# A decoder layer on one core: setup, context products and the packed self-attention output rewritten

## The edit

- Loads are issued at once, without the wait for `made_steps`. The initial keys and values are loaded from ScalarE's queue; of x, two tiles are loaded first and the rest last. GpSimd makes the identity first of all, and TensorE waits for that alone. The chunk of initial keys (`CH_KI`) comes after w_q's.
- The context's 192 columns are contracted as 96 + 96 rows.
- The chunk for a padded Wo is gone; Wo is transposed with the other three. The loop folds the two halves of the self-attention output into one packed tile, by a mask of rows: ScalarE scales one half, VectorE adds the other, GpSimd makes the high and low parts. The projection has 6 products in place of 12.
- The six value chunks (`CH_VW`) are spread over the first tile of self-attention, on banks 1 to 3; layer norm of the first tiles runs between the chunks before them.

```diff
@@ sync: loads
-        sp.wait_ge(made_steps, 11)
-        sp.dma_start(lastk[1:W, :, :], last_k).then_inc(ld["last"], 16)
         sp.dma_start(ctx_sb[:, :, :], ctx.rearrange("b k d -> k b d")).then_inc(ld["ctx"], 16)
-        sp.dma_start(vinit[W + 1:P, :], last_v.rearrange("w h d -> w (h d)")).then_inc(ld["lastv"], 16)
         sp.dma_start(xq_sb[:, :, :], xq.rearrange("(c p) n -> p c n", p=P)).then_inc(ld["xq"], 16)
-        for t, w, s in ((xk_sb, xk, "xk"), (xv_sb, xv, "xv")):
-            sp.dma_start(t[:, 0, :], w[0:P, :]).then_inc(ld[s], 16)
-            sp.dma_start(t[0:CD - P, 1, :], w[P:CD, :]).then_inc(ld[s], 16)
+        sp.dma_start(xk_sb[:, :, :], xk.rearrange("(c p) n -> p c n", p=CH)).then_inc(ld["xk"], 16)
+        sp.dma_start(xv_sb[:, :, :], xv.rearrange("(c p) n -> p c n", p=CH)).then_inc(ld["xv"], 16)
+        sp.dma_start(X[:, 0:2, :], xf[:, 0:2, :]).then_inc(ld["x"], 16)
         sp.dma_start(xo_sb[:, :, :], xo.rearrange("(c p) n -> p c n", p=P)).then_inc(ld["xo"], 16)
-        sp.dma_start(X[:, :, :], xf).then_inc(ld["x"], 16)
+        sp.dma_start(X[:, 2:NT, :], xf[:, 2:NT, :]).then_inc(ld["x2"], 16)
@@ gpsimd
+        pool.memset(ident[:, :], 0.0).then_inc(ident_made, 1)
+        pool.wait_ge(ident_made, 1)
+        pool.affine_select(out=ident[:, :], ..., pattern=[[-1, P]], channel_multiplier=1).then_inc(ident_made, 1)
...
+            if on[2]:
+                pool.wait_ge(a["of"], C + i - 1)
+                pool.wait_ge(a["op"], C + i - 2)
+                pass_waits(pool)
+                pool.tensor_copy(oth[:, :, :, :], whole[:, :, :, :]).then_inc(a["oh"], 1)
+                pool.wait_ge(a["oh"], C + i - 1)
+                pass_waits(pool)
+                pool.tensor_tensor(otl[:, :, :, :], whole[:, :, :, :], oth[:, :, :, :].bitcast(F32), ALU.subtract).then_inc(a["ol"], 1)
             if on[1]:
                 for s in (1, 2):
                     normalize(s)
@@ tensor: setup
-        pe.wait_ge(made_steps, 14)
+        pe.wait_ge(ident_made, 2)
         pe.wait_ge(ld["w4"], 64)
...
-                    pe.matmul(o, w_sb[:, 0, at:at + P], cT[:, 0, :], start=True, stop=False)
-                    last = pe.matmul(o, w_sb[0:CD - P, 1, at:at + P], cT[0:CD - P, 1, :], start=False, stop=True)
+                    for half in range(2):
+                        last = pe.matmul(o, w_sb[:, half, at:at + P], cT[:, half, :], start=half == 0, stop=half == 1)
...
-        pe.wait_ge(p_act, CHUNKS)
-        pe.wait_ge(p_dve, CHUNKS)
-        pe.wait_ge(made, 3)
-        pe.wait_ge(v_made, 2)
@@ tensor: self_attention, filling is the first body, first the second
+            if filling:
+                value_products(1)      # after the projections
...
+            if filling:
+                value_products(2)      # after the queries are stacked
+                value_products(3)
+            output(0)
             if on[2]:
-                pe.wait_ge(a["oh"], C + i - 1)
                 pe.wait_ge(a["ol"], C + i - 1)
                 pe.wait_ge(a["x1"], C + i - 2)
-                for g in range(2):
-                    for e in range(2):
-                        last = split_product(pe, self_m, (oth[:, 2 * g + e, ...], otl[:, 2 * g + e, ...]),
-                                             (WOh[:, 2 * g + e, :], WOl[:, 2 * g + e, :]), g + e == 0, g + e == 2)
+                for g in range(DC):
+                    last = split_product(pe, self_m, [m[:, g, :, :].rearrange("p b n -> p (b n)") for m in (oth, otl)],
+                                         (WTh[:, g, 3 * D:4 * D], WTl[:, g, 3 * D:4 * D]), g == 0, g == 1)
                 last.then_inc(a["op"], 1)
-            output(0)
...
+            if filling:
+                value_products(4)      # after the keys are stacked
+                value_products(5)
@@ tensor: start of the loop
         turned(0)
+        value_products(0)
@@ scalar
-        act.wait_ge(made_steps, 14)
+        act.wait_ge(last_made, 3)
+        act.dma_start(lastk[1:W, :, :], last_k).then_inc(ld["last"], 16)
+        act.dma_start(vinit[W + 1:P, :], last_v.rearrange("w h d -> w (h d)")).then_inc(ld["lastv"], 16)
         act.wait_ge(ld["last"], 16)
...
-                copy(oth[...].rearrange("p c b n -> p b c n"), self_o.rearrange("p (b c n) -> p b c n", b=2, c=4)).then_inc(a["oh"], 1)
+                nc.scalar.activation(of0[...], self_o.rearrange("p (c e n) -> p e c n", c=4, e=2)[:, 0, :, :],
+                                     ACT.Copy, scale=owner[:, 0:1]).then_inc(a["of0"], 1)
@@ vector
-                less_high(otl[...], self_o..., oth[...]).then_inc(a["ol"], 1)
+                dve.scalar_tensor_tensor(whole[...], self_o.rearrange("p (c e n) -> p e c n", c=4, e=2)[:, 1, :, :],
+                                         owner[:, 1:2], of0[...], ALU.mult, ALU.add).then_inc(a["of"], 1)
```

More of the change, by code:

```diff
@@ L159, in decoder_layer, with values_of @@
     K = idle.place("K", [P, PAIRS, 4, HB], F32R)
+    VZ = P + 2 * CK + P
+    VB_LOW = 2
+    VB = [idle.place("VBa", [P, VB_LOW, B, VZ], F32)]
+    def values_of(p):
+        return (VB[0], p) if p < VB_LOW else (VB[1], p - VB_LOW)
     V0 = [reg.place(f"V0_{i}", [P, D], F32) for i in range(2)]
@@ L268, in pass_waits @@
         eng.sem_inc(passed, 1)
-    ld = {n: sem("ld_" + n) for n in ("x", "w4", "ctx", "last", "lastv", "xq", "xk", "xv", "xo",
+    ld = {n: sem("ld_" + n) for n in ("x", "x2", "w4", "ctx", "last", "lastv", "xq", "xk", "xv", "xo",
                                       "small", "biases")}
     made = sem("made")
+    ident_made, last_made = sem("ident_made"), sem("last_made")
     made_steps = sem("made_steps")
@@ L310, in decoder_layer, with chunks_gone, chunks_gone_from @@
     block = block_ctx.__enter__()
-    CH_WT, CH_WO, CH_CT, CH_KI, CH_WQ, CH_K, CH_V, CH_A, CH_VW = 0, 2, 3, 4, 5, 7, 9, 11, 19
-    CHUNKS = 25
+    CH_WT, CH_CT, CH_WQ, CH_KI, CH_K, CH_V, CH_A, CH_VW = 0, 2, 3, 5, 6, 8, 10, 18
+    CHUNKS = 24
+    BANK_OF = [n % 4 for n in range(CH_VW)] + [1 + n % 3 for n in range(CHUNKS - CH_VW)]
+    def chunks_gone(n):
+        return max([m + 1 for m in range(n) if BANK_OF[m] == BANK_OF[n]], default=0)
+    def chunks_gone_from(bank):
+        return max(m + 1 for m in range(CHUNKS) if BANK_OF[m] == bank)
     HALF = FL // 2
@@ L439, in _ @@
         did(pool.memset(qs[:, :, :], 0.0))
[L440 to L443, removed]
+        did(pool.memset(rows16[:, :], 1.0))
+        did(pool.memset(zeros[:, :], 0.0))
         pool.wait_ge(made_steps, steps)
[L446 to L448 removed]
+        did(pool.affine_select(out=identb[:, :], in_=identb[:, :], compare_op=ALU.not_equal, fill=1.0,
+                               base=0, pattern=[[-1, P]], channel_multiplier=1))
         did(pool.affine_select(out=before[:, :], in_=before[:, :], compare_op=ALU.is_gt, fill=0.0,
@@ L665, in _ @@
             ps = begins(CH_WT + ch)
-            for n in range(3):
+            for n in range(4):
                 for r in range(DC):
@@ L670, in _ @@
             last.then_inc(p_pe, 1)
[L671 to L677, removed]
         pe.wait_ge(ld["ctx"], 16)
@@ L680, in _ @@
         for b in range(B):
[L681 to L689, removed]
+            for half in range(2):
+                last = pe.transpose(ps[0:CH, half, b * CK:(b + 1) * CK], ctx_sb[:, b, half * CH:(half + 1) * CH], ident[0:CK, 0:CK])
         last.then_inc(p_pe, 1)
@@ L698, in _ @@
             last.then_inc(p_pe, 1)
+        pe.wait_ge(ks_dup, 1)
+        pe.wait_ge(ks_lo, 1)
+        ps = begins(CH_KI)
+        for p in range(H // 2):
+            last = pe.transpose(ps[:, p // 4, p % 4 * W:(p % 4 + 1) * W],
+                                ks[0:W, 2 * p:2 * p + 2, :].rearrange("p h k -> p (h k)"), ident[0:W, 0:W])
+        last.then_inc(p_pe, 1)
         pe.wait_ge(p_act, CH_CT + 1)
@@ L723, in _, with value_products @@
         pe.wait_ge(p_dve, CH_V + 2)
-        for n, (b, c0) in enumerate(VW_CH):
+        def value_products(n):
+            b, c0 = VW_CH[n]
             ps = begins(CH_VW + n)
@@ L760, in self_attention @@
         def self_attention(i, par, on, starts=0):
+            filling, first = (type(i) is int and i == n for n in range(2))
             def scores(s):
@@ L769, in scores @@
                         pe.wait_ge(a_k0, starts + 1)
+                if first and s == 0:
+                    pe.wait_ge(p_act, CH_VW + 4)
+                    pe.wait_ge(p_dve, CH_VW + 4)
+                    pe.wait_ge(made, 3)
+                    pe.wait_ge(v_made, 2)
                 pe.wait_ge(a["exp"], n - 1)
@@ L781, in transposed @@
             def transposed(s):
+                if first and s == 0:
+                    pe.wait_ge(p_act, CHUNKS)
+                    pe.wait_ge(p_dve, CHUNKS)
                 t = i - 1 if s >= 0 else i - 2
@@ L804, in output @@
                 values = (V1 if s >= 2 else V0)[q]
+                at = (s % 2 * 2 + s // 2) * P
                 for j in range(4):
                     p = 4 * (s % 2) + j
```

(86 more changed lines are left out.)

136 lines of the change are left out of this document (74 added, 62 removed).

## The program it belongs to

```python
# x (2,1024,256), ctx (2,77,192)
x = x + attn(layernorm(x))      # 16 heads of 16, window of 64 keys, 63 initial keys and values
x = x + xattn(layernorm(x))     # 16 heads of 64 over the 77 context rows
x = x + ffn(layernorm(x))       # shared FFN plus top 2 of 8 experts

# attn:  q, k, v = x @ Wq.T, x @ Wk.T, x @ Wv.T ; softmax over the window ; out @ Wo.T
# xattn: q = x @ w_q ; k = ctx @ w_k ; v = ctx @ w_v
#        softmax(q k' / 8) v @ w_out + b_out
```

## Baseline

| | before |
|---|---|
| median of 3 runs | 866.91 us |
| the profiled execution: its own time, its span | 878.16 us, 876.4 us |
| granted TensorE clock, mean | 0.953 |
| busy: PE, DVE, ACT, POOL | 88%, 60%, 52%, 42% of the span |
| Wq, Wk, Wv, Wo loads issued | 0.79, 1.30, 1.81, 2.32 us |
| chain that ended last | PE 49%, DVE 17%, issue 12%, ACT 11% |

### Profiler output for the unedited kernel

The page is one execution under the profiler, slowest core; times in us unless marked ns, Lnnn a source line. Parts: engine busy times, 40 slices in busy tenths (PEclk is TensorE's granted clock), DMA queues, the critical chain, the costliest instruction groups (busy, mean ns, idle before and its releaser), DMA issues.

```text
span 876.4 us, 18391 instructions
## 1 busy us (share of the span) xinstructions
PE 772.5 (88%) x5662; PEld 689.2 (79%) x5693; DVE 523.3 (60%) x1187; ACT 452.9 (52%) x1600; POOL 370.6 (42%) x364
## 2 busy tenths in 40 slices
PE   3996799999999769999998898999999999997278
PEld 3685687887878558888888797998999999986177
DVE  5145588887887347899996445555445545541056
ACT  2142577887888548777675354433343434332043
POOL 4001244344444235577784691189716600006700
PEclk9997799999999879999999899999999999999579
DMA  5604012212222100000031242156623311112311
GB/s 159 171 1 144 35 63 97 96 49 97 98 73 71 61 7 2 13 24 24 30 126 45 96 145 67 36 169 210 198 84 120 114 42 36 43 36 85 105 47 60
DMA packets 47644, 69.65 MB, mean 79 GB/s; under 512 B 5005, under 2 KB 39333, under 8 KB 47589
## 3 DMA queue, kind: packets, MB, share of 16 engines
q1 hardware_dynamic: 37413, 39.71, 13.9%
q0 software_dynamic: 8576, 29.10, 10.4%
q10 hardware_dynamic: 1600, 0.15, 0.1%
HBM read 40.76 MB, written 28.18 MB: 79 GB/s over the span
## 4 chain that ended last, share of the span: by engine, by line
PE 49%; DVE 17%; issue 12%; ACT 11%; DMA 1%; POOL 0%; DVEq 0%; ACTq 0%; SPq 0%
PE PQ L260 11%; PE PQ L262 11%; PE PQ L261 10%; ACT prob L1132 4%; PE PQ L1019 4%; ACT prob L1194 3%; DVE ptl L1295 2%; PE PQ L955 2%; PE PQ L957 2%; PE PQ L956 2%; PE PQ L789 2%; DVE negm L1402 2%; PE PQ L777 1%; DVE negm L1515 1%; PE PQ L807 1%
## 5 line engine op out<-in xcount | busy, mean ns | idle before, releaser
L260 PE MATMUL PQ<-wts,hth 128*128 128x256 f32 x424 | 124.1, 293 | 5.0 <-DVE htl L1295 4.5
L262 PE MATMUL PQ<-wts,htl 128*128 128x256 f32 x424 | 119.6, 282 | 0.0
L261 PE MATMUL PQ<-wts,hth 128*128 128x256 f32 x424 | 119.2, 281 | 0.0
L1132 ACT ACTIVATE prob<-PQ,negm 128x128 f32<-128x128 f32 x256 | 90.5, 368 | 22.2 <-DVE negm L1402 21.7
L1194 ACT ACTIVATE prob<-PQ,negm 128x77 f32<-128x77 f32 x256 | 79.3, 348 | 40.1 <-DVE negm L1515 40.1
L1295 DVE TENSOR_TENSOR htl<-PQ,hth 128x512 fp32r<-128x512 f32 x106 | 68.8, 687 | 50.4 <-ACT hth L1062 50.3
L1062 ACT ACTIVATE hth<-PQ 128x512 fp32r<-128x512 f32 x106 | 58.6, 598 | 76.9 <-PE PQ L1019 76.9
L260 PEld LDWEIGHTS PQ<-wts,hth 128*128 128x128 f32 x424 | 80.5, 190 | 7.3 <-issue 3.7
L261 PEld LDWEIGHTS PQ<-wts,hth 128*128 128x128 f32 x424 | 80.9, 191 | 0.0
L262 PEld LDWEIGHTS PQ<-wts,htl 128*128 128x128 f32 x424 | 80.6, 190 | 0.0
L1265 ACT ACTIVATE hact<-PQ 128x512 f32<-128x512 f32 x74 | 44.4, 600 | 67.2 <-DVE PQ L1678 62.5
(11 more groups left out here) (237 smaller groups left out, 2349.7 us busy)
## 6 DMA issues: line engine op xcount, KB each, us to landing
slots<-zeros SPq DMA_DIRECT2D x16, 1024.0 KB, 4.3
raw<-in_L_ffn_exp_w_dram POOLq DMA_DIRECT2D x16, 1024.0 KB, 6.0
xf_sb<-slots SPq DMA_DIRECT2D x39, 128.0 KB, 2.0
slots<-y_sb SPq DMA_DIRECT2D x37, 128.0 KB, 1.7
b_all<-in_L_ffn_exp_b_dram POOLq DMA_DIRECT2D x6, 512.0 KB, 4.5
X<-in_x_dram SPq DMA_DIRECT2D x1, 2048.0 KB, 18.4
raw<-in_L_ffn_shared_w_dram SPq DMA_DIRECT2D x2, 1024.0 KB, 6.7
out_dram<-X SPq DMA_DIRECT2D x16, 128.0 KB
```

Of the source, the lines that this page charges most:

```text
L260: pe.matmul(o, lh, rh, start=start, stop=False)
L261: pe.matmul(o, lh, rl, start=False, stop=False)
L262: return pe.matmul(o, ll, rh, start=False, stop=stop)
L1132: last = nc.scalar.activation(prob[s][:, j, :], self_s[:, s % 2, j * P:(j + 1) * P], ACT.Exp, bias=negm[:, q, u:u + 1], accum_out=den[:, q ...
```

## Expected

TensorE was taken to pace the setup, the chain through ScalarE and VectorE the loop. Gains of 5 + 16 + 9 + 4 = 34 us gave 833 us, 8 in 10 between 820 and 847.

## On the chip

The kernel now needs 3.3% less time.

The kernel after takes 843.68 us (median of 10 runs, 838.79 to 851.47). The kernel before took 877.03 us in the 10 runs measured with it (865.85 to 880.97), so it is faster by 33.4 us by the medians; the ratio is 0.9669, 95% interval 0.9614 to 0.9724, which is 24 to 34 us of the 877. That ratio leaves out the executions that a comparison counts as disturbed, which in this kernel before are some of the longer ones, so it shows a little less than the medians do.

What follows compares the result with a forecast made beforehand.

Steps and rivals of the forecast that it cites:

- the term for the path from the value products to the first scores: Setup, value products to first scores: interleaving cuts 34.6 us to near 26 (14.8 + about 8 + some 3), 9 us gained.
- the term for the packed output: Sixteen self-attention tiles: projection falls from 12 products to 6; 0.25 us a tile counted, 4 us gained.
- The earlier start: Start of setup: identity first without its wait, one transposed chunk fewer, loads issued earlier; TensorE starts near 8 us, 5 us gained.
- The context products: 32 context products in setup: two equal halves of 96 rows avoid the price of alternating row shapes, 16 us gained.
- The way to slower: Sixteen tiles: GpSimd's split delays its normalizations by over 2 us each; at 2.5 us each, 877 us; slower given 0.03.

## Review

### Why the prediction was right in direction and, in part by luck, in the sum, and where it failed

The main cause of the faster kernel is in the setup, ahead of 57 us. In the two traces the first scores of self-attention come 38.2 us earlier, of 40.2 us in all. The largest part is the contraction of the context as 96 + 96 rows: its 32 products take 8.5 us after and took 25.9 us before. With it alone the kernel before took 860.4 us beside 879.1 us, and with 128 + 64 rows put back the kernel after took 859.7 us in place of 843.7 us. The second is the path from the first value product to the first scores, 18.9 us in place of 34.6; with the value chunks put back ahead of the first tile the kernel took 855.0 us.

Two steps of the prediction failed. The first is the value that the sum starts from: 866.91 us, where the ten runs measured with the kernel after have 877.03 us. That is 10.1 of the 10.7 us by which 843.68 us miss 833 us. The second is inside the sum: the term for the path from the value products to the first scores counted 11 us beside the value products where 4 us were measured, so 9 us of gain were forecast and 15.7 us came; and the term for the packed output counted 4 us where the tiles came no closer. The reading that interleaving fills the waits held; what the other engines would give back of the saved products was put too low.

- **The time and its start.** The forecast was 833 us, 34 us less than the 866.91 us of three runs. Measured was 843.68 us, 33.4 us less than 877.03 us. That the two gains agree is in part luck: in the two traces the four terms come to 5.2 + 17.4 + 15.7 + 1.7 = 40.0 us and not 34, and the medians are closer together mostly because the traced execution after was the fastest of its twelve. Later runs of the kernel before lay between 864.6 us (mean granted clock 0.951) and 882.6 us (0.932), and the ten lie in two groups, four at 866 to 867 us and six at 877 to 881 us; the first three all fell into the faster one. The profiled execution, 878.16 us, stood beside the 866.91 us and showed it: 11 us between them were put down to the profile. What makes the two groups isn't shown, as no execution of the faster one was traced.
- **The earlier start, 5 us expected.** The first context product moved from 24.39 to 19.22 us: 5.2 us. Right in this trace. In four other runs with the same code up to there that product started between 19.11 and 21.33 us, so the gain is 3 to 5 us. TensorE waited for the weights until 9.58 us, not 8, and no longer for the identity, which is ready at 1.5 us. Wo's load took 7.1 us to land in place of 5.8; that this is because more loads are under way beside it wasn't tried.
- **The context products, 16 us expected.** Measured 17.4 us. Right in size. The reading behind it, that 0.81 against 0.32 us is the price of alternating shapes, was about half of it. All these products ran at half clock in the kernel before, which the clock's column doesn't show; the equal products beside them that gave the 0.32 us were a mixture of both levels. Per product: 0.81 us = 0.51 us (96 rows at half clock) + 0.30 us of pause; after, 0.26 us. So 32 x 0.30 = 9.6 us came from pauses and 32 x 0.25 = 8 us from the clock. The clock is tied to the pauses, but not to them alone. In both runs of the new setup that changed the shape before every product it fell within 2 us of their start and stayed at half for 27.3 us; with 16 changes in place of 32 it was full throughout and the products took 11.5 us. With equal rows it never fell during these products, but it didn't always start full: they took 8.5 us in three traces of the new setup and 11.6 and 12.2 us in two whose clock was at half until 27.7 and 28.6 us. So the change is worth 13.7 to 17.4 us here, by how early the clock rises, and what decides that isn't shown.
- **From the value products to the first scores, 9 us expected.** Measured 15.7 us. The mechanism was right, that value products fill tile 0's waits, and tile 0's part was mis-sized: 8 us of work plus 3 us of waits were added to 14.8 us of value products, but its rows in the kernel before are at half clock for the most part, where its products start 0.21 us apart, and at the full clock they start 0.12 us apart; the waits vanished, as TensorE was busy in 18.89 of 18.9 us. That leaves about 4 us beside the value products, not 11.
- **The packed output, 4 us expected.** The step said that the chain through ScalarE and VectorE, with two steps more for GpSimd, would give back part of the 0.7 us a tile that TensorE saves. All of it was given back: the tiles are 12.75 us apart before and 12.74 after. The stretch from the first scores to cross-attention is 1.7 us shorter (221.8 and 220.1 us), but that goes with the clock, which was at half for 23.6 us of it before and for 13.7 us after: three other runs with this very loop, whose clock was at half for 23.9, 23.9 and 34.1 us of it, took 222.3, 222.6 and 226.1 us. At equal time at half clock the new loop is no faster. The freed time turned into a wait of TensorE for the evicted probabilities, 6.9 us in nine tiles. With the projection moved ahead of that wait and fed from a constant the tiles came 12.64 us apart, and TensorE waited for GpSimd's normalisation in its place. With the six products issued twice they came 13.44 us apart. Which step of the other engines holds the tiles stays open.
- **The way to slower** was GpSimd's split delaying the normalisations by over 2 us a tile. It didn't happen: its two steps take 0.40 and 0.72 us and fit into a gap of 1.3 us that GpSimd had ahead of the second normalisation, and the tiles are as far apart as before. The gap is used up, though.

### What to carry to other kernels

Split a contraction that doesn't fit into parts of equal rows, or at least group the parts by shape: a change between 128 and 64 rows costs 0.19 us at the full clock, and with one before every product the clock fell to half and stayed there for 27.3 us in both runs. Read the clock from the pace of equal instructions on both sides, and not only from its column, where a trace begins. Before counting the time of products taken away, ask what else paces the loop, and what idle time the engine that gets the new work has to give; here six of twelve products left and the loop kept its 12.7 us. Where the executions of a kernel fall into groups, three of them can all lie in one; take more before a forecast in us is built on their median.

### What the runs showed of the hardware that was not expected

- The clock's column can read 1.00 where TensorE runs at half: until 53.8 us in the kernel before, in which equal products started 0.256 us apart, and 0.131 us apart from there on.
- TensorE's pause at a change of row shape depends on the clock (0.19 and 0.30 us), not on the PSUM bank: 24.7 us for 32 products with banks never repeated, 25.1 us with neighbours in one bank.
- Halving the number of changes took away 13.6 of the 16.6 us that they cost (25.1, 11.5 and 8.5 us for 32, 16 and no changes): by an estimate from the 0.30 and 0.19 us a change, some 6 us of it in pauses, and the rest by the clock, which was full in place of half.
- The same kernel's executions differ by up to 18 us (864.6 to 882.6 us) with the mean granted clock between 0.951 and 0.930. The mean alone doesn't order them: 865.1 us and 878.2 us both came with 0.953, the second in the trace whose first 53.8 us are counted as full.
- The same setup at the same place can run at either clock: 32 equal products took 8.5 us in three traces and 11.6 and 12.2 us in two others.
